# Moving the second normalisation's first half, and the first feed-forward columns, into the last attention group

## The chip, the cores and the metric

The kernel runs on one core of one Trainium2 chip. The metric is device time in microseconds, the median of several runs. Five engines work beside each other: TensorE (PE in the profile; its weight loads are PEld), VectorE (DVE), ScalarE (ACT), GpSimd (POOL) and SyncE (SP), which here issues every DMA. They are ordered by semaphores alone.

## What is computed

Two layers on `x` of 2 x 1024 rows of 512 numbers. Each sublayer normalises its rows first and is added to the stream:

```python
x = x + _L0_attn_ref(_layernorm(x), wq, wk, wv, wo)      # 32 heads, 8 key/value heads of 128, rotary, causal
x = x + _L0_ffn_ref(_layernorm(x), w1, w2, w3)           # silu(x w1') * (x w2'), then w3'; 512 -> 1376 -> 512
x = x + _L1_attn_ref(_layernorm(x), weight, mask)        # x times a weight masked in blocks of 32 x 32
x = x + _L1_ffn_ref(_layernorm(x), A, B, Wr)             # 64 rank-16 experts, the top 16 of them per row
```

`_layernorm` takes mean and variance of a row: `(x - m) / sqrt(v + 1e-5)`. `w1`, `w2`, `w3` are first rounded block by block to 16 levels (nf4): the kernel does this beside attention, a few blocks in each attention group, and stores the result in device memory (`dq1`, `dq2`, `dq3`).

## The kernel before

The 2048 rows are 16 tiles of 128 rows; tiles 0 to 7 are batch 0, tiles 8 to 15 batch 1. The stream stays on chip in `resid` (called `x` in the functions). Every float32 product is made of three matmuls on a high and a low part (`split3`, lines 83 to 87): `hi*hi`, `hi*lo`, `lo*hi`. So whatever TensorE reads is first copied by ScalarE (the high part) and then subtracted by VectorE or GpSimd (the low part).

**Attention** (`phase_attention`) has 16 groups, one for each pair of key/value head and batch, written out by hand for each engine; the order in which the calls stand is the order of the work. The last group, `last_batch`, is head 7 of batch 1. For its last tile TensorE weighs the values with the probabilities (the last `weigh`), VectorE multiplies by the inverse sums (`scale_output`, line 2090), ScalarE copies the high part (line 1535), GpSimd makes the low part (`split_output`, line 603), TensorE multiplies with the output weights in 12 matmuls (`output`, lines 85 to 87), and VectorE adds to the stream (`add_output`, line 2097). In each group VectorE, ScalarE and GpSimd also do the nf4 levels (`nf4_level`, line 2134).

Between two phases all engines meet: each ends its block, and the next one starts when all have.

**Feed-forward** (`phase_ffn`) goes over the 1376 hidden columns in 11 passes `j` of 128 columns; the first pass is written out, passes 1 to 9 are a loop on each engine (`Fori`), pass 10 is written out. SP loads three blocks of the nf4 weights for a pass (lines 2689 to 2693); TensorE turns them (`transpose_w`, line 2749). A pass has four chunks `c` of four tiles: `gate_up(j, c)` makes 24 matmuls (gate and up), ScalarE takes the silu, VectorE multiplies, both split the product, and `down(j, c)` makes 12 matmuls whose results VectorE adds to the stream tile by tile (line 2962). TensorE's order in a pass is chunk 0, chunk 1, down 0, chunk 2, down 1, chunk 3, two turned weights of the next pass, down 2, down 3, the third turned weight.

The second normalisation stands at the start of this phase. VectorE takes row statistics (`row_stats`, line 108, one instruction a tile), makes mean and variance of a group of tiles in seven small steps (`variance`), ScalarE takes the root (line 134), VectorE inverts in six small steps (`invert`). The groups are tiles 0 to 3 and tiles 4 to 15. ScalarE normalises a tile (line 153) into one of two buffers `f_xn`, TensorE turns it with four transposes (line 2739) into bank 6 or 7 of PSUM, ScalarE copies the high part (line 2843), VectorE makes the low part (line 2926). In the first pass the tiles of the next chunk are turned between the matmuls of the present one: a set of four transposes behind every second group of three matmuls. The banks 4 to 7 also take the results of `down`.

Beside this the phase prepares the masked weight: GpSimd turns the mask to float32 (line 2721), VectorE sums it in rows of blocks (line 3003), TensorE sums over partitions (line 2820), VectorE makes keep flags (line 3007), and GpSimd multiplies the weight (line 2725). Before, this stands around the end of pass 0: TensorE waits there for the keep flags before pass 1.

Of the kernel before, what the change touches and what calls it, by code (L numbers as in the profile page):

```python
# [13 lines left out]
F32 = mybir.dt.float32  # L14
# [75 lines left out]
class RowNorm:  # L90

    def __init__(self, ctx, nc, name, groups, stats=None, tmp=None):
        self.groups = groups
        self.stats = stats if stats is not None else ctx.enter_context(nc.sbuf_tensor(name + "_stats", [P, NT, 6], F32))
        self.tmp = tmp if tmp is not None else ctx.enter_context(nc.sbuf_tensor(name + "_tmp", [P, 7, NT], F32))
        self.mean = ctx.enter_context(nc.sbuf_tensor(name + "_mean", [P, NT], F32))
        self.var_eps, self.root = self.tmp[:, 5, :], self.tmp[:, 6, :]
        self.rstd = ctx.enter_context(nc.sbuf_tensor(name + "_rstd", [P, NT], F32))
        self.shift = ctx.enter_context(nc.sbuf_tensor(name + "_shift", [P, NT], F32))
# [5 lines left out]
        self.chain = None  # L105

# [3 lines left out]
    def variance(self, v, nc, n):  # L110
# [5 lines left out]
        v.wait_ge(self.stats_done, s.stop)  # L116
# [39 lines left out]
def phase_attention(nc, x_in, x, ps, ident, ident_bf, causal, xT_dram, wq, wk, wv, wo, cosT, sinT, w1, w2, w3, dq1, dq2, dq3):  # L156

    with ExitStack() as ctx:
# [3 lines left out]
        def sem(name):  # L162
            return ctx.enter_context(nc.semaphore(name))

        xq = sb("a_xq", [P, 2, 2, 2, D], F32R)
# [35 lines left out]
                       probs_even[:, 1, P:P + 7 * NT].rearrange("p (k t) -> p k t", k=7))  # L201
# [129 lines left out]
        with nc.Block() as block:  # L331
            @block.sync
            def _(sp):
# [192 lines left out]

                def last_batch(kv, b):
# [16 lines left out]
                    store_nf4(B * kv + b, 1)  # L544

# [15 lines left out]
            def _(pool):  # L561
# [197 lines left out]

                def last_batch(kv, b):  # L760
# [36 lines left out]
                    split_output(kv, b, 7)  # L797
# [7 lines left out]
            def _(pe):  # L805
# [478 lines left out]

                def last_batch(kv, b):
# [152 lines left out]
                    output(kv, b, 7)  # L1438
# [7 lines left out]
            def _(act):  # L1446
# [446 lines left out]

                def last_batch(kv, b):
# [128 lines left out]
                    split_output(kv, b, 7)  # L2023
# [7 lines left out]
            def _(v):  # L2031
# [466 lines left out]

                def last_batch(kv, b):
# [120 lines left out]
                    invert(kv, b, 7)  # L2620
                    nf4_level(kv, b, 1, 12)
# [3 lines left out]
                    nf4_level(kv, b, 1, 14)  # L2625
                    split_probs(kv, b, 7, 6)
                    split_probs(kv, b, 7, 7)
                    add_output(kv, b, 6)
                    scale_output(kv, b, 7)
# [5 lines left out]
                last_batch(KV - 1, B - 1)  # L2635


def phase_ffn(nc, x, ps, ident, dq1, dq2, dq3, weight, mask, lora_a, router, norm3, m_hi, m_lo, a_raw, r_raw, a_loaded):

    with ExitStack() as ctx:  # L2640
        def sb(name, shape, dt):
# [802 lines left out]
```

## Time and profile before

| | |
|---|---|
| median of 3 runs | 2863.06 us (2862.28 to 2867.45) |
| profiled execution | 2867.08 us, span 2865.3 us |
| TensorE matmul busy | 2759.3 us (96%) |
| VectorE busy | 2007.7 us (70%) |
| ScalarE busy | 1591.0 us (56%) |
| GpSimd busy | 1059.3 us (37%) |
| mean granted TensorE clock | 0.984 |

Attention fills the span up to about 2160 us, feed-forward goes from there to about 2590 us, the last two sublayers take the rest. A busy share is an average over stages; the rows below are of single stages. A timeline row gives start, length, engine, line, operation, tile written and tiles read with their shapes, how many instructions were merged, and in brackets how long the engine was idle before and what released it. A matmul's recorded length overlaps that of the next one, so its pace is read from the starts or from a stage's length. The granted clock is a share of 2.4 GHz: 1.00 is 2.4 GHz, 0.50 is 1.2 GHz.

### The profile page before, as it was taken

How to read it: one execution, taken by the hardware profiler on the slowest of the kernel's cores; microseconds unless marked ns; L12 is line 12 of the kernel's file. 1: busy time of each engine (PE TensorE's matmuls, PEld its weight loads, DVE VectorE, ACT ScalarE, POOL GpSimd, SP SyncE). 2: the span in 40 equal slices, each digit the busy share in tenths (PEclk: the TensorE clock that was granted, in tenths of full speed). 3: DMA queues.
4: the chain of work that ended last, by engine and by line, in shares of the span. 5: the costliest groups of instructions: out<-in, count | busy, mean ns of one | idle time of the engine just before them, and what ended most of it. 6: DMA issues, size and time to landing. Idle time of an engine off the chain costs nothing. (4 is left out here: it accounts for less than half of the span.)

```text
span 2865.3 us, 44407 instructions
## 1 busy us (share of the span) xinstructions
PE 2759.3 (96%) x16426; PEld 2388.4 (83%) x16426; DVE 2007.7 (70%) x3212; ACT 1591.0 (56%) x3229; POOL 1059.3 (37%) x857
## 2 busy tenths in 40 slices
PE   5899999999999999999999999999996999998999
PEld 5788888888888888888888888888875788886998
DVE  5677787877778777777777786877775445457544
ACT  5566766666666666666666666666664111126221
POOL 3245545453555445354545544553520000003000
PEclk8999999999999999999999999999997999999999
DMA  5221313221231223222222322321213000002000
GB/s 205 81 76 45 98 49 82 81 65 50 72 88 44 76 71 91 57 68 68 65 57 68 98 47 72 75 78 53 57 20 87 22 22 22 22 11 59 16 23 23
DMA packets 116246, 176.46 MB, mean 62 GB/s; under 512 B 26001, under 2 KB 66961, under 8 KB 115921
## 3 DMA queue, kind: packets, MB, share of 16 engines
q1 hardware_dynamic: 116048, 173.85, 21.9%
q8 instruction: 122, 2.00, 0.3%
q14 instruction: 76, 0.61, 0.1%
HBM read 151.39 MB, written 22.42 MB: 61 GB/s over the span
## 5 line engine op out<-in xcount | busy, mean ns | idle before, releaser
L1527 ACT CAST a_pT_hi<-ps 128x512 fp32r<-128x512 f32 x576 | 330.9, 586 | 342.1 <-PE ps L863 288.7
L821 PE MATMUL ps<-a_xq,a_w_hi 128*128 128x256 f32 x1536 | 440.0, 286 | 3.4 <-DVE a_w_lo L2153 3.4
L2043 DVE TENSOR_REDUCE a_nmax<-ps 128x1 f32<-128x896 f32 (+7 forms) x512 | 383.7, 752 | 80.3 <-PE ps L853 75.1
L822 PE MATMUL ps<-a_xq,a_w_hi 128*128 128x256 f32 x1536 | 436.9, 284 | 0.0
L823 PE MATMUL ps<-a_xq,a_w_lo 128*128 128x256 f32 x1536 | 436.6, 284 | 0.0
L2053 DVE TENSOR_TENSOR a_pT_lo<-ps,a_pT_hi 128x512 fp32r<-128x512 f32 x576 | 384.4, 684 | 70.8 <-ACT a_pT_hi L1527 68.8
L576 POOL TENSOR_TENSOR a_swapped<-a_swapped,a_sin 128x512 f32<-128x512 f32 (+1 forms) x192 | 220.0, 1146 | 569.3 <-ACT a_swapped L1490 438.6
L821 PEld LDWEIGHTS ps<-a_xq,a_w_hi 128*128 128x128 f32 x1536 | 296.3, 193 | 10.7 <-issue 3.5
L603 POOL TENSOR_TENSOR a_oT_lo<-a_o_raw,a_oT_hi 128x512 fp32r<-128x512 f32 x128 | 177.0, 1383 | 338.8 <-ACT a_oT_hi L1535 338.8
L852 PE MATMUL ps<-a_kT_lo,a_qT_hi 128*128 128x512 f32 (+5 forms) x768 | 301.3, 392 | 0.0
L822 PEld LDWEIGHTS ps<-a_xq,a_w_hi 128*128 128x128 f32 x1536 | 296.4, 193 | 4.9
L1464 ACT ACTIVATE q_sign<-q_val 128x576 bf16<-128x576 f32 x416 | 285.7, 687 | 20.0 <-DVE q_neg L2134 20.0
L823 PEld LDWEIGHTS ps<-a_xq,a_w_lo 128*128 128x128 f32 x1536 | 296.5, 193 | 0.0
L847 PE MATMUL ps<-a_kT_hi,a_qT_hi 128*128 128x512 f32 (+5 forms) x768 | 274.2, 357 | 4.3 <-ACT a_probs_even L1522 3.4
L85 PE MATMUL ps<-a_pT_hi,a_v_hi 128*128 128x512 f32 x576 | 244.4, 424 | 21.1 <-DVE a_pT_lo L2053 21.0
L853 PE MATMUL ps<-a_kT_hi,a_qT_lo 128*128 128x512 f32 (+5 forms) x768 | 262.4, 342 | 0.0
L2134 DVE SCALAR_TENSOR_TENSOR q_pos<-q_sign,q_pos 128x576 f32<-128x576 bf16 x224 | 225.0, 1004 | 13.1 <-ACT q_sign L1464 12.5
L86 PE MATMUL ps<-a_pT_lo,a_v_hi 128*128 128x512 f32 x576 | 229.3, 398 | 0.0
L87 PE MATMUL ps<-a_pT_hi,a_v_lo 128*128 128x512 f32 x576 | 229.0, 398 | 0.0
L1522 ACT ACTIVATE a_probs_odd<-ps,a_nmax 128x256 f32<-128x256 f32 (+3 forms) x256 | 204.0, 798 | 31.4 <-DVE a_nmax L2043 30.4
L1522 ACT ACTIVATE a_probs_even<-ps,a_nmax 128x128 f32<-128x128 f32 (+3 forms) x256 | 177.4, 695 | 75.4 <-DVE a_nmax L2043 68.9
L85 PE MATMUL ps<-a_wo_hi,a_oT_hi 128*128 128x512 f32 x512 | 204.9, 400 | 3.2 <-POOL a_oT_lo L603 3.2
(210 smaller groups left out, 6594.9 us busy)
## 6 DMA issues: line engine op xcount, KB each, us to landing
a_xq<-xT_scratch SPq DMA_DIRECT2D x62, 1024.0 KB, 7.2
a_scale_row<-inv_scratch SPq DMA_DIRECT2D x128, 256.0 KB, 4.6
q_raw<-in_L_ffn_w_dram SPq DMA_DIRECT2D x48, 192.0 KB, 6.8
dq_scratch<-q_deq SPq DMA_DIRECT2D x96, 96.0 KB, 3.4
a_w_raw<-in_L_attn_wq_dram SPq DMA_DIRECT2D x14, 512.0 KB
resid<-in_L_attn_x_dram SPq DMA_DIRECT2D x4, 1024.0 KB, 9.5
a_wo_raw<-in_L_attn_wo_dram SPq DMA_DIRECT2D x8, 512.0 KB, 7.3
a_w_raw<-in_L_attn_wo_dram SPq DMA_DIRECT2D x8, 512.0 KB, 6.1
```

Source lines behind the costliest of these rows:

```text
L85: pe.matmul(out, l_hi, r_hi, start=start, stop=False)
L821: pe.matmul(out, w_hi[:, u, k, cols], x_hi, start=k == 0, stop=False)
L822: pe.matmul(out, w_hi[:, u, k, cols], x_lo, start=False, stop=False)
L823: mm = pe.matmul(out, w_lo[:, u, k, cols], x_hi, start=False, stop=k == KD - 1)
L847: pe.matmul(out, qT_hi[q], kT_hi[:, keys], start=True, stop=False)
L852: pe.matmul(out, qT_hi[q], kT_lo[:, keys], start=False, stop=False)
L853: mm = pe.matmul(out, qT_lo[q], kT_hi[:, keys], start=False, stop=True)
L1464: nc.scalar.activation(nf_sign[:, (half + k) % 2, :], nf_val[:, :], ACT.Sign, bias=-offset, scale=scale) \
L1522: nc.scalar.activation(tile_probs(s, r), scores(s, r), ACT.Exp, bias=nmax[:, s % 2, r:r + 1], accum_out=rsum[:, s % 2, r:r + 1]).then_inc( ...
L1527: nc.scalar.copy(pT_hi[:, ring_slot(t, j), :], ps[:, ring_bank(t, j), :]).then_inc(ring_hi_done, 1)
L2043: nc.vector.tensor_reduce(nmax[:, s % 2, r:r + 1], scores(s, r), mybir.AxisListType.XY, ALU.max, negate=True).then_inc(max_done, 1)
L2053: nc.vector.tensor_tensor(pT_lo[:, m, :], ps[:, ring_bank(t, j), :], pT_hi[:, m, :].bitcast(F32), ALU.subtract).then_inc(ring_free, 1)
```

## The change

1. In the last attention group the tail for tile 7 of batch 1 goes in two halves of two heads each: VectorE (`scale_half`), ScalarE and GpSimd (`split_half`) work on 256 columns instead of 512, and TensorE (`output_halves`) waits for each half.
2. The statistics of tiles 0 to 7, which this group does not write, are taken there (`norm2`), two ahead of the last weightings and six behind the scaling, with their variance, root and inversion, before VectorE's last add. Their results lie in `keep`, which the phases share.
3. SP loads the three weight blocks of pass 0 at the end of attention (`load_ffn`), into the buffer `xq` of attention, which becomes the buffer of the weight blocks.
4. In the feed-forward phase the statistics of tiles 8 to 15 (`n2b`) go between the first splits. ScalarE normalises even tiles, GpSimd odd ones. There are four buffers `xn` (they are the tile `m_mask`, before the mask uses it) and four banks, 4 to 7. TensorE turns weights and tiles by turns, and in pass 0 a tile is turned behind the first and the third group of three matmuls instead of the second and the fourth.
5. The mask's steps move: the reduction to pass 1, behind chunk 2, the sums behind pass 1; only the first write to that bank in pass 2 waits for the keep flags. The mask is loaded into the adapter buffer `a_raw`, which is loaded after the cast.
6. The loops over passes 1 to 9 are written out on TensorE, ScalarE, VectorE and SP.

VectorE's order at the end of attention, before. `a_o_raw` is the scaled output of the last tile, `resid` the stream, L331 and L2921 are the seam between the phases:

```order
L2048 RECIPROCAL a_rinv<-a_rsum 128x4
L2134 SCALAR_TENSOR_TENSOR q_pos<-q_sign,q_pos 128x576
L2053 TENSOR_TENSOR a_pT_lo<-ps,a_pT_hi 128x512 x2
L2134 SCALAR_TENSOR_TENSOR q_pos<-q_sign,q_pos 128x576 x2
L2053 TENSOR_TENSOR a_pT_lo<-ps,a_pT_hi 128x512 x2
L2097 TENSOR_TENSOR resid<-resid,ps 128x512
L2090 TENSOR_TENSOR a_o_raw<-ps,a_scale_row 128x512
L2097 TENSOR_TENSOR resid<-resid,ps 128x512
L331 UNCONDITIONAL_BRANCH
L2921 UNCONDITIONAL_BRANCH
L108 BN_STATS n_stats<-resid 128x6 x4
```

And now, from the scaling on (`a_w_raw` holds the statistics and the intermediate results):

```order
L2553 TENSOR_TENSOR a_o_raw<-ps,a_scale_row 128x256 x2
L114 BN_STATS a_w_raw<-resid 128x6 x6
L125 TENSOR_TENSOR a_w_raw<-a_w_raw 128x8
L126 TENSOR_TENSOR a_w_raw<-a_w_raw 128x8
L128 TENSOR_TENSOR a_w_raw<-a_w_raw 128x8
L129 TENSOR_SCALAR n_mean<-a_w_raw 128x8
L131 SCALAR_TENSOR_TENSOR a_w_raw<-a_w_raw 128x8
L133 SCALAR_TENSOR_TENSOR a_w_raw<-a_w_raw 128x8
L135 TENSOR_SCALAR a_w_raw<-a_w_raw 128x8
```

The six steps of the inversion follow, then the last add to `resid`, then the seam. Two more statistics stand further ahead, one behind the reciprocal and one before the last pair of `a_pT_lo`.

TensorE's first instructions of the feed-forward phase, before (`f_g_raw`, `f_u_raw`, `f_d_raw` are the weight blocks, `f_xn` the normalised tiles):

```order
L2749 MATMUL ps<-ident,f_g_raw 128x128 x4
L2749 MATMUL ps<-ident,f_u_raw 128x128 x4
L2749 MATMUL ps<-ident,f_d_raw 128x128 x4
L2739 MATMUL ps<-ident,f_xn 128x128 x16
L85 MATMUL ps<-f_xT_hi,f_wT_hi 128x512
L86 MATMUL ps<-f_xT_lo,f_wT_hi 128x512
L87 MATMUL ps<-f_xT_hi,f_wT_lo 128x512
L85 MATMUL ps<-f_xT_hi,f_wT_hi 128x512
L86 MATMUL ps<-f_xT_lo,f_wT_hi 128x512
L87 MATMUL ps<-f_xT_hi,f_wT_lo 128x512
L2739 MATMUL ps<-ident,f_xn 128x128 x4
```

And now (`a_xq` holds the weight blocks, `m_mask` the normalised tiles):

```order
L2829 MATMUL ps<-ident,a_xq 128x128 x4
L2819 MATMUL ps<-ident,m_mask 128x128 x4
L2829 MATMUL ps<-ident,a_xq 128x128 x4
L2819 MATMUL ps<-ident,m_mask 128x128 x4
L2829 MATMUL ps<-ident,a_xq 128x128 x4
L2819 MATMUL ps<-ident,m_mask 128x128 x8
L85 MATMUL ps<-f_xT_hi,f_wT_hi 128x512
L86 MATMUL ps<-f_xT_lo,f_wT_hi 128x512
L87 MATMUL ps<-f_xT_hi,f_wT_lo 128x512
L2819 MATMUL ps<-ident,m_mask 128x128 x4
L85 MATMUL ps<-f_xT_hi,f_wT_hi 128x512
```

The same seven sets of four transposes stand ahead of the first gate matmul, in another order; the next tile is turned three matmuls earlier.

ScalarE in the first pass now (`n2b_tmp` is the root of tiles 8 to 15, `f_xT_hi` a copied tile, `f_wT_hi` a copied weight, `f_h_hi` the hidden split):

```order
L140 ACTIVATE n2b_tmp<-n2b_tmp 128x8
L2922 CAST f_xT_hi<-ps 128x4x128 x2
L2917 ACTIVATE m_mask<-resid,n_shift,n_rstd 128x512
L2922 CAST f_xT_hi<-ps 128x4x128 x2
L2917 ACTIVATE m_mask<-resid,n_shift,n_rstd 128x512
L2948 ACT_TABLE_LOAD
L2948 ACTIVATE f_silu<-ps 128x512
L2922 CAST f_xT_hi<-ps 128x4x128 x2
L2917 ACTIVATE m_mask<-resid,n_shift,n_rstd 128x512
L2922 CAST f_xT_hi<-ps 128x4x128 x2
L2917 ACTIVATE m_mask<-resid,n_shift,n_rstd 128x512
L2953 CAST f_h_hi<-f_h 128x512
```

Before, the same stretch held four normalised tiles a chunk, the last of them before the chunk's last two copies:

```order
L153 ACTIVATE f_xn<-resid,n_shift,n_rstd 128x512
L2843 CAST f_xT_hi<-ps 128x4x128
L153 ACTIVATE f_xn<-resid,n_shift,n_rstd 128x512
L2843 CAST f_xT_hi<-ps 128x4x128 x2
L2873 ACT_TABLE_LOAD
L2873 ACTIVATE f_silu<-ps 128x512
L153 ACTIVATE f_xn<-resid,n_shift,n_rstd 128x512 x2
```

Now the root stands ahead of the copies of tiles 4 and 5, and the last normalised tile of chunk 1 stands behind the chunk's last copies, directly ahead of the hidden split.

The core of the diff:

```diff
                 def last_batch(kv, b):            # VectorE
+                    norm2.row_stats(nc, x, 0)
                     nf4_level(kv, b, 1, 12)
 ...
-                    scale_output(kv, b, 7)
+                    scale_half(kv, b, 7, 0)
+                    scale_half(kv, b, 7, 1)
+                    for t in range(2, TB):
+                        norm2.row_stats(nc, x, t)
+                    norm2.variance(v, nc, 0)
+                    norm2.invert(v, nc, 0)
                     add_output(kv, b, 7)
 ...
+                def load_ffn(kv, b):              # SP, the last call of its last group
+                    sp.wait_ge(unit_full, unit_no(kv, b, 3, 2) + 1)
+                    sp.wait_ge(nf_padded, 48)
+                    sp.wait_ge(nf_stored, 48 * 2 * NG)
+                    for k, src in ((0, dq1), (1, dq2)):
+                        sp.dma_start(xq[:, 0, 0, k, :].bitcast(F32), src[0:P * D].rearrange("(p d) -> p d", p=P)) \
+                            .then_inc(f_loaded[k], 16)
 ...
             def _(pool):
+                for t in range(1, NT, 2):
+                    wait_normed(pool, t)
+                    nc.gpsimd.tensor_scalar(xn[:, t % XN, :], x[:, t, :], norm.mean[:, t:t + 1], norm.rstd[:, t:t + 1],
+                                            ALU.subtract, ALU.mult).then_inc(xn_ready[1], 1)
 ...
+                pool.wait_ge(xT_full, NT)
                 nc.gpsimd.tensor_copy(m_f[:, :, :], m_int[:, :, :]).then_inc(m_cast, 1)
 ...
                 def turn_x(c):                    # ScalarE
                     t = PER * c
 ...
+                    for i in range(PER):
+                        split_x(t + i)
+                        if i % 2 == 1 and t + PER + i < NT:
+                            normalize(t + PER + i - 1)
 ...
                 whole(0)                          # TensorE
+                whole(1)
                 pe.wait_ge(m_ones_ready, 1 + P // MASK_BLOCK)
                 pe.wait_ge(m_rows_ready, 1)
-                pe.wait_ge(h_done, NC)
                 pe.matmul(ps[:, BANK_SUMS, 0:KD * MB], m_ones[:, :], ...)
-                pe.wait_ge(m_keep_ready, 1)
-                with pe.Fori(1, LAST) as j:
+                for j in range(2, LAST):
                     whole(j)
 ...
-                measure(0)                        # VectorE, feed-forward
-                norm.invert(v, nc, 0)
-                measure(1)
-                norm.invert(v, nc, 1)
-                for k in range(3):
-                    split_w(0, k)
-                for t in range(2 * PER):
+                norm.row_stats(nc, x, TB)
+                norm.row_stats(nc, x, TB + 1)
+                split_x(0)
+                split_w(0, 0)
+                split_x(1)
+                split_w(0, 1)
+                split_x(2)
+                split_x(3)
+                norm.row_stats(nc, x, TB + 2)
+                split_w(0, 2)
+                for t in range(TB + 3, NT):
+                    norm.row_stats(nc, x, t)
+                norm.variance(v, nc, 0)
+                for t in range(PER, 2 * PER):
                     split_x(t)
+                    if t == PER:
+                        norm.invert(v, nc, 0)
```

## Rows read from the trace of the kernel before

**Rows 1.** Windows: length, busy us (instructions) of the engines, granted clock, DMA share, GB/s.

```profile
2000.00:2150.00 150.00, 143.44 (x860) 121.74 (x859) 111.55 (x164) 93.00 (x193) 63.48 (x51) 0.97 0.16 37
2150.00:2181.50 31.50, 12.78 (x46) 9.23 (x44) 21.07 (x52) 9.98 (x17) 3.82 (x7) 0.64 0.69 190
2181.50:2240.90 59.40, 49.59 (x213) 39.50 (x214) 27.77 (x41) 22.02 (x35) 3.14 (x4) 0.87 0.06 17
2275.00:2547.00 272.00, 272.00 (x1250) 225.91 (x1248) 134.98 (x217) 51.50 (x88) 0.00 (x0) 1.00 0.08 23
```

**Rows 2.** Timeline of the end of attention: start, length, engine, line, operation, idle before.

```profile
2149.21 1.29 SPq L389 DMA_DIRECT2D dq_scratch<-q_deq  x3
2150.81 0.40 PE L87 MATMUL ps<-a_pT_hi,a_v_lo 128*128 128x512 f32 x1
2151.24 1.05 DVE L2090 TENSOR_TENSOR a_o_raw<-ps,a_scale_row 128x512 f32<-128x512 f32 x1 [0.71 <-PE ps L87]
2153.02 1.26 POOL L603 TENSOR_TENSOR a_oT_lo<-a_o_raw,a_oT_hi 128x512 fp32r<-128x512 f32 x1 [3.84 <-ACT a_oT_hi L1535]
2154.43 0.46 PE L85 MATMUL ps<-a_wo_hi,a_oT_hi 128*128 128x512 f32 x1 [3.22 <-POOL a_oT_lo L603]
2159.04 0.69 DVE L2097 TENSOR_TENSOR resid<-resid,ps 128x512 f32<-128x512 f32 x1 [6.75 <-PE ps L87]
```

**Rows 3.** Timeline of the start of the feed-forward phase.

```profile
2160.06 2.47 DVE L108 BATCH_NORM_STATS2 n_stats<-resid 128x6 f32<-128x512 f32 x4 [0.32 <-PEq L331]
2162.56 0.17 DVE L119 TENSOR_TENSOR n_tmp<-n_stats 128x4 f32<-128x4 f32 x1
2162.89 1.11 PE L2749 MATMUL ps<-ident,f_g_raw 128*128 128x128 f32 x4 [3.88 <-DMA f_g_raw<-dq_scratch]
2164.82 0.16 DVE L148 SCALAR_TENSOR_TENSOR n_shift<-n_mean,n_rstd 128x4 f32<-128x4 f32 x1
2171.23 1.89 POOL L2721 CAST m_mask<-m_mask_int 128x2048 f32<-128x2048 int32 x1 [10.32 <-DMA m_w<-in_L_attn_weight_dram]
2172.15 1.01 DVE L119 TENSOR_TENSOR n_tmp<-n_stats 128x12 f32<-128x12 f32 x1
2174.18 1.50 ACT L153 ACTIVATE f_xn<-resid,n_shift,n_rstd 128x512 f32<-128x512 f32 x2
2175.03 1.97 PE L2739 MATMUL ps<-ident,f_xn 128*128 128x128 f32 x8 [8.73 <-ACT f_xn L153]
2175.47 1.88 DVE L2936 TENSOR_TENSOR f_wT_lo<-ps,f_wT_hi 128x512 fp32r<-128x512 f32 x3
2176.18 0.58 ACT L2843 CAST f_xT_hi<-ps 128x512 fp32r<-128x512 f32 x1 [0.50 <-PE ps L2739]
```

**Rows 4.** Windows of the first pass: chunks, a stall, downs, and the start of pass 1.

```profile
2181.50:2191.20 9.70, 9.65 (x40) 7.72 (x40) 2.07 (x3) 3.77 (x6) 0.00 (x0) 0.76 0.09 20
2192.70:2200.40 7.70, 7.53 (x40) 5.96 (x40) 2.76 (x4) 5.60 (x9) 0.00 (x0) 1.00 0.01 2
2200.40:2202.60 2.20, 0.21 (x2) 0.00 (x0) 1.33 (x3) 1.95 (x4) 0.00 (x0) 1.00 0.00 0
2202.60:2207.10 4.50, 4.49 (x13) 3.54 (x14) 2.59 (x4) 1.05 (x2) 0.00 (x0) 0.62 0.00 0
2207.10:2214.30 7.20, 7.20 (x41) 5.96 (x39) 2.78 (x5) 3.19 (x5) 0.00 (x0) 1.00 0.00 0
2221.00:2230.10 9.10, 9.10 (x45) 7.38 (x43) 3.56 (x5) 2.19 (x4) 0.00 (x0) 1.00 0.00 1
2237.90:2244.30 6.40, 6.38 (x15) 5.01 (x16) 0.00 (x0) 0.60 (x1) 3.92 (x4) 0.51 0.18 57
```

**Rows 5.** Timeline of TensorE at three places: end of pass 0, starts of passes 1, 2.

```profile
2231.71 0.47 PE L85 MATMUL ps<-f_wT_hi,f_h_hi 128*128 128x512 f32 x1 [1.49 <-DVE resid L2962]
2237.91 0.79 PE L85 MATMUL ps<-f_xT_hi,f_wT_hi 128*128 128x512 f32 x1 [2.62 <-DVE m_keep L3007]
2274.46 0.60 PE L2749 MATMUL ps<-ident,f_d_raw 128*128 128x128 f32 x4
```

More of the change, by code:

```diff
@@ L90, with __init__ @@
 class RowNorm:
-    def __init__(self, ctx, nc, name, groups, stats=None, tmp=None):
+    def __init__(self, ctx, nc, name, groups, stats=None, tmp=None, keep=None):
         self.groups = groups
[L94 to L99, printed above, removed]
+        self.mean, self.rstd, self.shift = keep if keep is not None else \
+            [ctx.enter_context(nc.sbuf_tensor(name + part, [P, NT], F32)) for part in ("_mean", "_rstd", "_shift")]
         self.stats_done = ctx.enter_context(nc.semaphore(name + "_stats_done"))
@@ L105, in __init__, with place @@
         self.chain = None
+        self.base = groups[0][0]
+        if stats is None:
+            stats = ctx.enter_context(nc.sbuf_tensor(name + "_stats", [P, NT, 6], F32))
+            tmp = ctx.enter_context(nc.sbuf_tensor(name + "_tmp", [P, 7, NT], F32))
+        if stats is not False:
+            self.place(stats, tmp)
+    def place(self, stats, tmp):
+        self.stats, self.tmp = stats, tmp
+        self.var_eps, self.root = self.tmp[:, 5, :], self.tmp[:, 6, :]
     def row_stats(self, nc, x, t):
@@ L1283, in batch, with output_halves @@
                     weigh(kv, b, 7, 7)
+                def output_halves(kv, b, t):
+                    for r in range(REP):
+                        if r % 2 == 0:
+                            pe.wait_ge(oT_ready, tile_no(kv, b, t) + r // 2 + 1)
+                        q = slice(r * P, (r + 1) * P)
+                        mm = split3(pe, ps[:, bank_y(t), :], oT_hi[:, q], oT_lo[:, q], wo_hi[:, r, :], wo_lo[:, r, :],
+                                    r == 0, r == REP - 1)
+                    mm.then_inc(y_full, 1)
                 def last_batch(kv, b):
@@ L1892, in batch, with split_half @@
                     split_output(kv, b, 7)
+                def split_half(kv, b, t, half):
+                    n = tile_no(kv, b, t)
+                    q = slice(2 * P * half, 2 * P * (half + 1))
+                    act.wait_ge(o_scaled, n + half + 1)
+                    if half == 0:
+                        act.wait_ge(y_full, n)
+                    nc.scalar.copy(oT_hi[:, q], o_raw[:, q]).then_inc(oT_hi_done, 1)
                 def last_batch(kv, b):
@@ L2635, in _, with phase_ffn @@
                 last_batch(KV - 1, B - 1)
-def phase_ffn(nc, x, ps, ident, dq1, dq2, dq3, weight, mask, lora_a, router, norm3, m_hi, m_lo, a_raw, r_raw, a_loaded):
+def phase_ffn(nc, x, xq, keep, norm2, loaded, ps, ident, dq1, dq2, dq3, weight, mask, lora_a, router, norm3, m_hi, m_lo, a_raw, r_raw, a_loaded):
     with ExitStack() as ctx:
@@ L2901, in _ @@
                     split_w(1, k)
-                with act.Fori(1, LAST) as j:
+                for j in range(1, LAST):
                     chunk(j, 0)
@@ L3001, in _ @@
                 chunk(0, 3)
[L3002 to L3004 removed]
                 rest(0)
[L3006 to L3009 removed]
+                for j in range(1, LAST):
                     chunk(j, 0)
@@ L3403, in program @@
             a_loaded = late.enter_context(nc.semaphore("e_a_loaded"))
-            phase_ffn(nc, resid, ps, ident, dq1, dq2, dq3, weight, mask, lora_a, router, norm3, m_hi, m_lo, a_raw, r_raw, a_loaded)
-            phase_masked_and_lora(nc, resid, ps, ident, norm3, m_hi, m_lo, a_raw, r_raw, lora_b, out)
+            phase_ffn(nc, resid, xq, keep, norm2, f_loaded, ps, ident, dq1, dq2, dq3, weight, mask, lora_a, router, norm3, m_hi, m_lo, a_raw, r_raw, a_loaded)
+            phase_masked_and_lora(nc, resid, xq, ps, ident, norm3, m_hi, m_lo, a_raw, r_raw, lora_b, out)
 def rope_tables():
```

171 lines of the change are left out of this document (102 added, 69 removed).

## Prediction

> **What bounds the kernel now.** I read the coarse windows first, then the timeline around the seam between attention and feed-forward, then windows cut at the stages of the first feed-forward pass. Before the seam and after it TensorE is the bound: it is busy 143 of 150 us up to 2150 us, and 272.0 of 272 us over eight passes from 2275 us, so 34.0 us a pass [rows 1]. Between them it is not: 12.8 of 31.5 us busy at a mean granted clock of 0.64, then 49.6 of 59.4 us at 0.87 [rows 1]. Whatever this change is worth lies between 2151 us and the end of the second pass, whose last transposes start at 2274.46 us [rows 5]; behind that point a pass keeps its matmuls and TensorE has no gap to close.
>
> The tail is a relay. The last weighting matmul starts at 2150.81; VectorE scales (1.05 us), ScalarE copies, GpSimd subtracts (1.26 us), TensorE has waited 3.22 us when its output starts at 2154.43, and VectorE adds the result at 2159.04 [rows 2]. At the start of the feed-forward block VectorE begins 0.33 us behind the end of that add (2159.73 to 2160.06); TensorE waits 3.88 us for the first weights and then 8.73 us for the first normalised tile, since ScalarE comes to it only behind the root of the other twelve tiles [rows 3]. The first gate matmul runs at 2181.5. The first pass then has stalls of 1.5, 2.2, again 2.2 (2221.0 less a down of 4.5 is 2216.5, where chunk 2 ended at 2214.3) and 1.5 us, stretches at the low level of the clock (1.2 GHz, granted 0.5) that make 12 down matmuls last 4.5 us, and last the wait for the mask, 2.62 us, with a low-clock stretch of 6.4 us for 15 matmuls behind it, 0.427 each [rows 4, 5]. At the high level (2.4 GHz) a matmul takes 0.227 and a set of four transposes 0.44: a chunk of 24 and four sets is 7.2, a pass of 144 and three sets 34.0 [rows 1, 4].
>
> **The change, part by part.** All sums are made in the profiled execution, 2867.08 us with a span of 2865.3; it was 4.0 us longer than the median of 2863.06, and I take the difference off the median.
>
> *Tail.* VectorE's new chain from 2151.24: two half scalings, 1.05 together and some 0.05 for the second start, 1.1; six statistics at 2.47/4 = 0.62, 3.7; mean, variance, ScalarE's root and inversion 2.42 for four tiles (2162.56 to 2164.98; a step takes 0.16 to 0.17 for one column a tile, so eight tiles cost hardly more); the add 0.69; the seam 0.33. Sum 8.2, so the block begins at 2159.5 instead of 2160.06: gain 0.6. TensorE is covered by it: with halves the relay is about 0.55 + 0.45 + 0.7 = 1.7 us (half of rows 2, with a start each), so output runs from 2153.1 and, even at the low clock, 4.6 us to 2157.7, before VectorE asks for it at 2158.5. Thus the halves are worth nothing of their own; without VectorE's chain they would bring 1.5 us. Of the two statistics put ahead of the last weightings (0.62 each) the second is covered by TensorE's 12 output matmuls for the tile before; the first has no such cover in the order, so the two cost between 0 and 0.6, with the cover gone 1.2; I take 0. The table load for the root falls into ScalarE's wait. The weight loads now stand on SP behind the last store (issued by 2150.5, rows 2): if store and load each take what the load took before (at most 2.9 us from 2160.0 to 2162.89), the weights are there by about 2157.6, before 2159.5. SP has nothing queued behind them but the seam. Uncovered, each microsecond late is one lost.
>
> *Start of the block.* B = 2159.5. TensorE has seven sets of four transposes; eight took 1.97 at the low clock, which I assume as it was idle, so 0.9 a set: the last is drained at B + 6.6. Its inputs come in time: ScalarE's tiles 0 and 2 at B + 0.8 and B + 1.5 (two in 1.50). GpSimd's normalise of 512 columns is not in the trace. From below: 2048 columns cast in 1.89, so 0.47; from above: two tensors subtracted, 1.26. I take 1.05, nearer the second because two scalars are read beside the tile; tile 3 is then there at B + 2.2 (B + 2.6 at the top bound), where TensorE wants it at B + 5.5. Behind the last transposes ScalarE's copy 0.58, VectorE's 1.88/3 to 0.69, and 0.15: the first gate matmul at B + 8.0 = 2167.5 instead of 2181.5. Gain so far 14.0.
>
> *Chunk 0.* Matmuls 9.7 us as before (mean clock 0.76), to 2177.2. Chunk 1 must wait for tile 7, and its road is now: VectorE's six statistics and a weight split, 4.4 (to 2171.8); the parts of that 2.42, variance 1.0, root 0.25; ScalarE, which stands at that root, then copies tile 4 (0.58); VectorE's 0.69 and the inversion 1.2 (2175.5); ScalarE normalises tile 8 (0.8), copies 6 and 7 (1.1); VectorE 0.69. Chunk 1 starts at 2178.2 instead of 2192.7: gain 14.5. Were the clock high from B, chunk 0 would end by 2174 and this road would still hold the start near 2177.
>
> *Chunks 1 and 2.* 7.2 us each at full clock. The last transposes now have three matmuls behind them (0.7 us less stall); but in chunk 1 ScalarE normalises tile 14 between the last copy and the hidden split (0.8 more). So the stall is 2.3 (was 2.2), the low clock follows as it did, and the first down ends at 2178.2 + 7.2 + 2.3 + 4.5 = 2192.2: gain 14.9. In chunk 2 no tile is normalised: stall 1.5. Behind a stall of 1.5 the clock stayed at 1.00 (chunk 1, rows 4), so the down takes 2.7: end 2203.6, was 2221.0. Gain 17.4.
>
> *The mask.* The 9.1 us to 2230.1 stay. VectorE's reduction leaves, with it 1.5 to 1.6 of stall and the two sum matmuls (0.3): gain 19.3. The 2.6 wait and the low clock behind it (6.4 for what needs 3.4) go: gain 25.0. The sums return behind the second pass: 0.3 back. In that pass the reduction lies beside 5.4 us of gate matmuls on a VectorE that is busy 135 of 272 us; the keep flags are asked for only a chunk later. GpSimd's cast waits for the 16th tile and only the masking stands behind it, which the last pass uses; SP's adapter loads behind the cast are for the phase after. Uncovered, the reduction would cost its old 1.5. What is late next: ScalarE in the first pass.
>
> *Unrolled passes.* A pass shows no gap at its loop ends (272.0 of 272.0), so nothing is gained; chunk 3 of the first pass, written out already, has the same pace. From above: attention is code in line too, and if all its idle time (6.6 of 150 us, rows 1) were code that comes late, a pass would lose 1.5 us and nine passes 13.5. From below 0. I take 0, as chunk 3 shows it.
>
> **Sum: 24.7 us**; 2863.06 - 24.7 = 2838.4.
>
> One price is missing in this sum. VectorE's step of 12 columns took 1.01 us where its like took 0.17; it began while GpSimd's cast ran and ended with it [rows 3]. The Trainium skill (SBUF — State Buffer, Who interferes with whom) says that a VectorE instruction with two SBUF inputs and a GpSimd instruction reading SBUF exclude each other for a whole instruction; the trace agrees, with that 1.01. By the rule the change brings up to one GpSimd normalise (1.05) into each of VectorE's chains, and the sum would be 22.6. In my times GpSimd is done before the variance steps (B + 7 against B + 12.3), so I leave it out.
>
> **Rivals.**
> 1. *The clock stays low longer.* TensorE is thinly used from 2151 to 2167; before, after such a stretch, it was granted 0.76 on the mean of chunk 0's 9.7 us, which is 4.7 us at 0.50. If chunk 1 too ran at 1.2 GHz: 24 matmuls at 0.427 and four sets at 0.9 make 13.8 instead of 7.2, 6.6 more; gain 18.1, 2845. If chunk 2 as well: 2850. Against: in chunk 0 the clock recovered under the same use.
> 2. *The clock holds.* No low stretch in the first down (1.8 less), and the block's transposes at the high level, with chunk 1 at 2177: gain 27.7, 2835. For it: denser work before each stall. Against: 2.2 us of stall brought the drop both times.
> 3. *Slower: code fetch of nine unrolled passes.* TensorE gets over 1100 more instruction rows in line. It decides from 24.7/9 = 2.7 us of stall per pass; at 3.5 a pass the kernel takes 2870. For it: more code than before. Against: attention is written out too and keeps TensorE at 143 of 150 us. The Trainium skill (Runtime: NRT & Kernel Launch, Instruction fetch mechanics) says the opposite, that fetch runs ahead in sequence and a taken branch breaks it; no row shows such a break in the loop.
> 4. *The seam does not move work.* VectorE's add stands behind the chain; if the statistics or root met waits I do not see, the block would begin later, by perhaps 3 us: 2841, in the range. That the gain vanishes (within 0.2%, 5.7 us, about what a measurement here can tell from no change) would take 19 us of new waits.
>
> **Chances.** Forecast (gain 22 to 27) 0.66; rival 1 0.14; rival 2 0.13; no change 0.03; slower 0.04. Faster is then 0.93. The range goes from rival 2 less 2 us for the spread of runs, 2833, to rival 1's first form and 2 us, 2847.
>
> **What would show it.** Right: the block's first instructions near 2159.5, first gate matmul 8 us behind them, chunk 1 some 10.7 us later with ScalarE's copy and VectorE's split as releaser, one low-clock down instead of two, no stall behind the first pass, passes of 34.0 us unchanged, the second pass's last transposes near 2250. Wrong: passes longer than 34.1 us; a wait of TensorE for a GpSimd tile or the weights; VectorE's small steps near 1 us; granted clock of 0.50 through chunk 1.

## The result and the profile after

The changed kernel takes 2831.16 us (median of 4 runs, 2830.83 to 2834.03) beside 2864.73 (2862.28 to 2867.45) of the kernel before: a ratio of 0.9887, 95% interval 0.9875 to 0.9899, or 33.6 us less. The forecast was 24.7 us less, 2838.4 in a range of 2833 to 2847: the direction was right, but the gain was larger than any case reckoned with. The profiled execution took 2830.83 us, its span is 2829.1; before, 2867.08 and 2865.3. The spans differ by 36.2 us, and three reference points split them:

| | before | after | difference |
|---|---|---|---|
| start of the last weighing matmul of attention (call it W) [rows 2] | 2150.81 | 2139.62 | 11.2 |
| W to the last transposes of pass 1 [rows 5], with the sums that follow them after the change | 123.65 | 98.1 | 25.6 |
| from there to the end | 590.8 | 591.4 | -0.6 |

The middle row is the stretch that the prediction costed, and it came out within 1 us of the sum. The first row is a stretch in which it expected nothing. Windows of the kernel after, with the columns of [rows 1]: the end of attention, W to the first gate matmul, the rest of pass 0, eight passes.

```profile
1990.00:2139.60 149.60, 142.80 (x861) 121.71 (x861) 113.47 (x165) 92.64 (x193) 63.93 (x51) 0.98 0.15 38
2139.60:2154.90 15.30, 8.70 (x43) 5.99 (x41) 12.54 (x31) 8.74 (x15) 8.08 (x6) 0.89 0.55 181
2154.90:2203.30 48.40, 41.66 (x200) 33.53 (x201) 29.13 (x55) 16.46 (x29) 12.36 (x11) 0.96 0.07 22
2237.60:2509.60 272.00, 272.00 (x1249) 225.74 (x1248) 134.51 (x217) 51.49 (x88) 4.08 (x4) 1.00 0.08 24
```

The start is 15.3 us long instead of 30.7, at a mean granted clock of 0.89 instead of 0.64, and the eight passes are as before. The timeline of the kernel after from W on, as in [rows 2, 3]:

```profile
2139.62 0.40 PE L87 MATMUL ps<-a_pT_hi,a_v_lo 128*128 128x512 f32 x1
2140.06 1.11 DVE L2553 TENSOR_TENSOR a_o_raw<-ps,a_scale_row 128x256 f32<-128x256 f32 x2 [0.73 <-PE ps L87]
2141.09 3.65 DVE L114 BATCH_NORM_STATS2 a_w_raw<-resid 128x6 f32<-128x512 f32 x6
2142.05 0.47 PE L85 MATMUL ps<-a_wo_hi,a_oT_hi 128*128 128x512 f32 x1 [2.02 <-POOL a_oT_lo L783]
2147.20 0.68 DVE L2143 TENSOR_TENSOR resid<-resid,ps 128x512 f32<-128x512 f32 x1
2148.21 0.63 PE L2829 MATMUL ps<-ident,a_xq 128*128 128x128 f32 x4 [1.79 <-PEq L339]
2148.24 8.24 POOL L2792 TENSOR_SCALAR m_mask<-resid,n_mean,n_rstd 128x512 f32<-128x512 f32 x4 [5.65 <-POOLq L339]
2152.43 0.66 PE L2819 MATMUL ps<-ident,m_mask 128*128 128x128 f32 x4 [0.53 <-POOL m_mask L2792]
2154.90 0.47 PE L85 MATMUL ps<-f_xT_hi,f_wT_hi 128*128 128x512 f32 x1 [1.81 <-DVE f_xT_lo L3008]
2165.31 0.47 PE L85 MATMUL ps<-f_xT_hi,f_wT_hi 128*128 128x512 f32 x1 [2.87 <-DVE f_xT_lo L3008]
2174.80 0.50 PE L85 MATMUL ps<-f_wT_hi,f_h_hi 128*128 128x512 f32 x1 [1.92 <-DVE f_h_lo L3029]
2187.07 0.51 PE L85 MATMUL ps<-f_wT_hi,f_h_hi 128*128 128x512 f32 x1 [1.96 <-DVE f_h_lo L3029]
```

VectorE runs its new chain with no gap but 0.28 us for ScalarE's root, and adds the output at its end; TensorE's output, from 2142.05, lies under it. The weights are there when the block starts: no wait for a DMA is left. The 2.62 us for the keep flags [rows 5] are gone.

The other 11.2 us are in attention, whose instructions stand in the same order as before up to its last group. Below are groups of TensorE's matmuls and of its weight loads (PEld) from 300 to 2100 us. A line gives the number, the busy us, the mean ns of one and the idle time before. It is one of the three lines that project x, first in the kernel before, then after:

```profile
L823 PE MATMUL ps<-a_xq,a_w_lo 128*128 128x256 f32 x1336 | 377.5, 283 | 0.0
L823 PEld LDWEIGHTS ps<-a_xq,a_w_lo 128*128 128x128 f32 x1336 | 255.3, 191 | 0.0
```

```profile
L849 PE MATMUL ps<-a_xq,a_w_lo 128*128 128x256 f32 x1337 | 372.5, 279 | 0.0
```

A projection matmul lasts 4 ns less. From start to start they stand 120.3 ns apart before and 117.1 after (means of over 200 neighbours between 1000 and 1100 us). A recorded length overlaps the next matmul, so it is this distance in time that sets the pace. The other matmuls of attention are unchanged (weighing 395 and 395 ns, output 397 and 396). There are 4608 of these (1536 on each of three lines), so 3 ns are 14 us, enough for the 11.2. What the change did there stands in its diff: the three small `keep` arrays, 192 bytes in a partition, are now allocated between `a_xq`, which the projection streams, and the weights that it loads. By the sizes of the arrays, the weights stood 20,480 bytes behind x before, a multiple of 128; after, 20,672.

### The profile page after: what moved, and what is told of

It reads as the page before. It is cut to its first block and busy times, and to the rows that moved or that the text cites. A ratio compares the mean times of both kernels' runs of the same rounds, so it can differ in the third digit from the quotient of the medians.

```text
span 2829.1 us, 43837 instructions
## 1 busy us (share of the span) xinstructions
PE 2737.8 (97%) x16426; PEld 2369.6 (84%) x16426; DVE 2006.2 (71%) x3213; ACT 1585.1 (56%) x3222; POOL 1077.9 (38%) x866
## 5 line engine op out<-in xcount | busy, mean ns | idle before, releaser
L847 PE MATMUL ps<-a_xq,a_w_hi 128*128 128x256 f32 x1536 | 434.6, 283 | 3.4 <-DVE a_w_lo L2199 3.4
L848 PE MATMUL ps<-a_xq,a_w_hi 128*128 128x256 f32 x1536 | 431.6, 281 | 0.0
L849 PE MATMUL ps<-a_xq,a_w_lo 128*128 128x256 f32 x1536 | 430.8, 280 | 0.0
L847 PEld LDWEIGHTS ps<-a_xq,a_w_hi 128*128 128x128 f32 x1536 | 292.0, 190 | 10.6 <-issue 3.6
L848 PEld LDWEIGHTS ps<-a_xq,a_w_hi 128*128 128x128 f32 x1536 | 291.9, 190 | 5.0
```

The lines of the kernel that those rows point to most:

```text
L847: pe.matmul(out, w_hi[:, u, k, cols], x_hi, start=k == 0, stop=False)
L848: pe.matmul(out, w_hi[:, u, k, cols], x_lo, start=False, stop=False)
L849: mm = pe.matmul(out, w_lo[:, u, k, cols], x_hi, start=False, stop=k == KD - 1)
```

## Experiments

Each ratio is to the kernel before, timed beside the run on the same chip; runs that were not timed together are best compared by it. e1, e2, e3 and e4 were timed together, and so were e5 to e8 and e9 to e11.

| run | time, us | ratio, 95% |
|---|---|---|
| e1: before, weights 192 bytes further from x | 2856.45 | 0.9963 (0.9950 to 0.9975) |
| e2: after, distance as before | 2843.91 | 0.9914 (0.9897 to 0.9930) |
| e3, e4: before, 128 and 64 bytes | 2862.35, 2850.71 | one run each |
| e5: after, ScalarE normalises all tiles | 2834.49 | 0.9889 (0.9873 to 0.9906) |
| e6: before, mask moved | 2862.12 | 0.9983 (0.9974 to 0.9993) |
| e7: after, passes in loops | 2832.75 | 0.9884 (0.9868 to 0.9900) |
| e8: after, first half of the norm late | 2839.68 | 0.9908 (0.9891 to 0.9924) |
| e9: after, 64 bytes | 2823.36 | 0.9852 (0.9836 to 0.9868) |
| e10: e9 with 64-byte pads in the later phases | 2835.30 | 0.9895 (0.9879 to 0.9912) |
| e11: e9 with a pad before the keys | 2827.84 | 0.9869 (0.9852 to 0.9885) |
| e12: e9 with 32-byte pads in the feed-forward block | 2833.79 | 0.9883 (0.9866 to 0.9899) |

### Is it the addresses?

The theory is that the projections gain by where their operands stand. The rival is that attention became faster by the changed code or only in one execution. e1, and with two or one of the arrays e3 and e4:

```diff
         xq = sb("a_xq", [P, 2, 2, 2, D], F32R)
+        early = {part: sb("n1" + part, [P, NT], F32) for part in ('_mean', '_rstd', '_shift')}
         w_raw = sb("a_w_raw", [P, KD, 2 * HD], F32)
```

> The kernel before, with one edit: the three 64-byte arrays of the first norm are allocated between the x buffer and the weight buffers of attention, so that everything behind them stands 192 bytes further in SBUF, at the addresses of the kernel after; no instruction is added, removed or moved. Theory A (addresses): the projection matmuls run at 279 to 280 ns instead of 283 to 284, their weight loads at 188 instead of 191, attention ends some 11 us earlier and the kernel takes about 11 us less (2852 to 2855 beside 2863 to 2865). Rival B (the gain of attention comes from the changed code or from the profiled execution): no change within 2 us, matmuls at 283 to 284 ns.

> The kernel before with two of the three arrays between x and weights: a shift of 128 bytes. If the gain hangs on a step of 64 bytes (x and weights on different halves of 128 bytes), matmuls stay at 283 to 284 ns and the time at 2863 to 2865; if any shift off the old distance does it, 279 to 280 ns and about 11 us less.

> The kernel before with one of the three arrays between x and weights: a shift of 64 bytes. Theory A in either form expects 279 to 280 ns and about 2853 us; were 192 bytes in particular needed, 283 to 284 ns and 2863 to 2865.

e2, the opposite edit in the kernel after:

```diff
+        keep = [sb(name, [P, NT], F32) for name in ("n_mean", "n_rstd", "n_shift")]
         xq = sb("a_xq", [P, 2, 2, 2, D], F32R)
-        keep = [sb(name, [P, NT], F32) for name in ("n_mean", "n_rstd", "n_shift")]
```

> The kernel after, with the three small arrays allocated ahead of the x buffer instead of behind it: x buffer and weights both stand 192 bytes further than before, so their distance is again that of the kernel before, and their own addresses are 64 bytes off a multiple of 128. Theory A1 (what counts is how x and weights stand to each other): projection matmuls back at 283 to 284 ns, the kernel 11 us slower than after, about 2842. Theory A2 (what counts is the weights' own address): 279 to 280 ns and about 2831. Rival B (changed code made attention faster, not addresses): 279 to 280 ns and about 2831 too, but then the run with the shift alone shows no gain.

The same group in e1, e3 and e2, the matmuls and their weight loads:

```profile
L824 PE MATMUL ps<-a_xq,a_w_lo 128*128 128x256 f32 x1336 | 372.1, 279 | 0.0
L824 PEld LDWEIGHTS ps<-a_xq,a_w_lo 128*128 128x128 f32 x1336 | 250.7, 188 | 0.0
```

```profile
L824 PE MATMUL ps<-a_xq,a_w_lo 128*128 128x256 f32 x1336 | 376.4, 282 | 0.0
L824 PEld LDWEIGHTS ps<-a_xq,a_w_lo 128*128 128x128 f32 x1336 | 251.7, 188 | 0.0
```

```profile
L849 PE MATMUL ps<-a_xq,a_w_lo 128*128 128x256 f32 x1344 | 380.0, 283 | 0.0
L849 PEld LDWEIGHTS ps<-a_xq,a_w_lo 128*128 128x128 f32 x1344 | 257.0, 191 | 0.0
```

From start to start: 117.1 ns in e1, 115.5 in e4, 119.5 in e3, 120.1 in e2. With no instruction moved e1 gains 0.0037 of the time, 10.6 us; e4 is as fast or faster, e3's one run lies 1.3 us below the fastest of the kernel before beside it, too little to tell. So the step is not "any shift": 64 and 192 bytes help, 128 hardly. In e2 both operands moved by the same 192 bytes, the changed code stayed, and the pace is the old one. The rival falls, and so does the form in which the weights' own address counts: it is how the two stand to each other. (The address of x alone does not count either: e1 left it where it was.)

All fourteen profiles of this case sort by the distance, whichever code they run. From the 577th of the 4608 projection matmuls to W they take:

| weights stand further than before by | profiles | us |
|---|---|---|
| 0 bytes | before, e2, e6 | 1852.1 to 1854.3 |
| 128 | e3 | 1849.3 |
| 192 | after, e1, e5, e7, e8 | 1840.4 to 1843.2 |
| 64 | e4, e9, e10, e11, e12 | 1835.6 to 1838.4 |

So the 11.2 us between two profiles carry an uncertainty of some 2 us. By the timed ratios the distance is worth 10.6 us (e1) or 7.7 us (after's ratio beside that of e2).

e2 is also the change without its accident. Its ratio of 0.9914 is 24.6 us (20 to 29.5); the prediction's sum was 24.7. With an interval of some 10 us the agreement to a tenth is luck; what it shows is that the sum was of the right size.

### The parts that the sum was made of

e6 moves the mask alone, in the kernel before:

```diff
+                        if isinstance(j, int) and j == 2 and bank == BANK_SUMS:
+                            pe.wait_ge(m_keep_ready, 1)
...
                 whole(0)
+                whole(1)
...
                 pe.wait_ge(m_rows_ready, 1)
...
-                pe.wait_ge(m_keep_ready, 1)
-                with pe.Fori(1, LAST) as j:
+                whole(2)
+                with pe.Fori(3, LAST) as j:
...
+                add(1, 1)
                 v.wait_ge(m_cast, 1)
                 nc.vector.tensor_reduce(m_rows[:, :, :], ...
...
+                chunk(1, 3)
```

> The kernel before, with the mask's reduction, its sums and the wait for the keep flags moved behind the second pass, and nothing else. By the prediction's sum this alone is worth 7.2 us (1.6 of stall, 0.3 of sums, 2.6 of wait and 3.0 of low clock, less 0.3 given back): 2856 to 2860 beside 2863 to 2868. Rival (the low clock behind the first pass comes from the stall of its last down and stays): 3.0 less, a gain of 4.

In TensorE's timeline of e6 no row from 2228 to 2266 us has idle time ahead of it; the third weight's transposes, which end a pass, are these two:

```profile
2230.39 0.60 PE L2749 MATMUL ps<-ident,f_d_raw 128*128 128x128 f32 x4
2264.44 0.60 PE L2749 MATMUL ps<-ident,f_d_raw 128*128 128x128 f32 x4
```

Pass 1 takes 34.05 us from the one to the other, where it took 39.9 with the wait and the low clock (2234.53 to 2274.46 before). Counted from the second down (2216.52 before, 2214.12 here), the stretch to the second of these went from 57.9 to 50.3 us: 7.6, where the prediction has 7.5 up to this point. The timed gain is 4.7 us (2.0 to 7.5 by the interval), and the median of 2862.12 misses the expected 2856 to 2860. It is 3.8 us above the profiled execution, the fastest of ten. What the others lost goes with the clock: the four executions up to 2860.34 us have a mean granted clock of 0.985 to 0.987, the six from 2861.85 on one of 0.984 to 0.986. In which stage it fell no profile shows. So the stall, the sums and the wait are gone in this profile, and the low clock of pass 1 with them; that it stays away in every execution is not shown, and the times do not exclude the rival's 4.

e8 puts the norm's first half back to the start of the block:

```diff
-                    for t in range(2, TB):
-                        norm2.row_stats(nc, x, t)
-                    norm2.variance(v, nc, 0)
-                    norm2.invert(v, nc, 0)
                     add_output(kv, b, 7)
...
+                norm2.square_root(act, nc, 0)
...
+                for t in range(TB):
+                    norm2.row_stats(nc, x, t)
+                norm2.variance(v, nc, 0)
+                norm2.invert(v, nc, 0)
                 norm.row_stats(nc, x, TB)
```

> The kernel after, with the second norm's first half (eight statistics, variance, root, inversion) back at the start of the feed-forward block; weights still loaded early, chunk order and the rest as after. Theory A (the early start comes from this chain lying under the last output matmuls): VectorE's add then follows TensorE's output at once, the block starts some 1 us earlier, but its first normalisation waits 7.5 to 8 us for the chain: first gate matmul some 7 us later, 2838 to 2839, and up to 4.7 more if TensorE's clock falls in that wait. Rival (the gain at the start comes from the early weights and from not waiting for the other half's root, the chain is covered either way): within 2 us of 2831.

```profile
2145.10 0.63 PE L2821 MATMUL ps<-ident,a_xq 128*128 128x128 f32 x4 [1.05 <-PEq L337]
2153.38 1.12 PE L2811 MATMUL ps<-ident,m_mask 128*128 128x128 f32 x4 [7.65 <-ACT m_mask L2909]
2160.08 0.77 PE L85 MATMUL ps<-f_xT_hi,f_wT_hi 128*128 128x512 f32 x1 [2.46 <-DVE f_xT_lo L3001]
```

These rows of TensorE's timeline show the chain's price in the open: 7.65 us of wait for the first normalised tile, the first gate matmul at W + 21.5 instead of 15.3, and behind the wait a set of transposes at 1.12 us, the low clock. The two statistics ahead of the last weightings moved with the rest. e8 is 6.9 us slower than e7, which was timed beside it, and 8.5 than after: the chain's place under the last output matmuls is worth about 7 us.

e5 takes GpSimd's tiles away:

```diff
-                for t in range(1, NT, 2):
-                    wait_normed(pool, t)
-                    nc.gpsimd.tensor_scalar(xn[:, t % XN, :], x[:, t, :], ...
...
+                normalize(1)
...
+                normalize(3)
```

> The kernel after, with ScalarE normalising all 16 tiles of the second norm (0.75 us each) and GpSimd none. In the kernel after GpSimd took 2.06 us for a tile and TensorE waited 0.22 and 0.53 us for it. Theory A (the price of a GpSimd tile is hidden, ScalarE is the engine the start waits for): ScalarE's road to the fourth tile grows by two normalisations less what it waits now, first gate matmul 0.5 to 1.5 us later behind the block's start, chunk 1 some 0.8 later, 1 to 3 us slower than after (2832 to 2834). Rival (GpSimd's 2.06 us is what the start waits for): first gate matmul up to 0.8 us earlier, 2830.

The group of GpSimd's normalisations after, and that of ScalarE's in e5 (from 2140 and 2145 us on):

```profile
L2792 POOL TENSOR_SCALAR m_mask<-resid,n_mean,n_rstd 128x512 f32<-128x512 f32 x8 | 16.5, 2073 | 15.3 <-DVE n_shift L154 6.1 <-POOLq L339 5.7 <-PE ps L2819 3.5
```

```profile
L2913 ACT ACTIVATE m_mask<-resid,n_shift,n_rstd 128x512 f32<-128x512 f32 x16 | 12.2, 815 | 3.5 <-PEq L339 2.2 <-DVE n_shift L154 1.4
```

The first gate matmul comes 0.3 us later behind W, chunk 1 1.4, the first down 2.1. The median is 1.7 above that of e7, timed beside it, and 3.3 above after's, and the intervals overlap. That is what the hidden price expects, but the times alone do not settle it: GpSimd's slow tiles cost at most about 1 us of waits and save perhaps 2.

e7 puts the passes back into loops:

```diff
-                for j in range(2, LAST):
+                whole(2)
+                with pe.Fori(3, LAST) as j:
                     whole(j)
```

> The kernel after, with passes 3 to 9 of TensorE, 2 to 9 of ScalarE and 3 to 9 of VectorE and SyncE back in loops instead of written out. Theory A (writing out costs and brings nothing): 2831 within 2 us, a pass of 34.05 us. Rival 1 (the 0.6 us lost behind the second pass is the written-out code): 0.6 faster, a pass of 34.00. Rival 2 (the written-out code hides a loop cost): slower by more than 3 us.

The ratio is the same as after's (0.9884 and 0.9887). Six passes inside the loop, 2307.47 to 2511.55, take 34.01 us each. Written out, a pass takes 34.05 us in the profile of after and 34.00 to 34.01 in those of e2, e5, e8 and e9, so the loop costs nothing that shows. The Trainium skill (Runtime: NRT & Kernel Launch, Instruction fetch mechanics) says that branching breaks sequential prefetch where the target lies outside the two pages held, and names that as a reason to unroll. In this loop the trace shows no such break. The 0.6 us lost behind pass 1 is in e7 too (557.44 us from pass 2's last transposes to the end, in both), so it is not the written-out code; what it is stays open.

### How far does the address effect reach?

e9 has two of the arrays ahead of x and one behind it:

```diff
+        keep = [sb(name, [P, NT], F32) for name in ("n_mean", "n_rstd")]
         xq = sb("a_xq", [P, 2, 2, 2, D], F32R)
-        keep = [sb(name, [P, NT], F32) for name in ("n_mean", "n_rstd", "n_shift")]
+        keep.append(sb("n_shift", [P, NT], F32))
```

> The kernel after, with two of the three small arrays ahead of the x buffer and one behind it: weights 64 bytes further from x than in the kernel before (after: 192). By the profile of the run with the 64-byte shift projection matmuls take 278 ns instead of 279 to 280, and 4608 of them at some 1.2 ns are 5 us: 2826 to 2828. Rival (64 and 192 bytes are the same, the difference was one profile's): 2831 within 2 us.

It takes 2823.36 us (2821.53 to 2825.66), with the projections 115.7 ns apart, below the expected 2826 to 2828, and its interval lies below that of the kernel after: the fastest version here, 1.5% below before. 64 and 192 bytes are not the same. e10, e11 and e12 look for the same elsewhere:

```diff
+        sb("f_pad", [P, 16], F32)
         wT_hi, wT_lo = sb("f_wT_hi", [P, 3, D], F32R), sb("f_wT_lo", [P, 3, D], F32R)
...
+        sb("f_pad2", [P, 16], F32)
         hT_hi, hT_lo = sb("f_h_hi", [P, N], F32R), sb("f_h_lo", [P, N], F32R)
```

> The run with 64 bytes between x and weights, and besides pads of 64 bytes in the feed-forward block (between x and weights, and between weights and the hidden columns) and in the adapter phase (ahead of its x), so that these matmuls too read their two operands 64 bytes off a multiple of 128. Theory A-wide (every three-part matmul gains some 3 ns): some 1400 feed-forward matmuls at 3 ns are 4 us, a pass of 33.6 instead of 34.05 us; adapter matmuls of the masked weight at 393 to 398 instead of 402 to 406 ns. Rival A-narrow (only matmuls of 256 columns, which are shorter than twice a weight load, feel it): passes of 34.05 us, no change beside that run.

> The run with 64 bytes between x and weights, and besides a pad of 64 bytes between queries and keys in attention. A-wide: score matmuls of 384 columns below 338 ns and weight loads of the low keys below 197 ns, 2000 score matmuls at 3 ns are 6 us. A-narrow: no change beside the run without this pad.

> The run with 64 bytes between x and weights in attention, and besides pads of 32 bytes (instead of the 64 that made a pass 0.9 us longer) between x and weights and between weights and hidden columns of the feed-forward block. Theory A (what counts is on which 64 bytes the operands stand; half a step changes nothing): a pass of 34.05 us, 2823 within 2 us. Theory B (the further from a multiple of 128 the slower): half the loss, a pass of 34.5 us, 2828. Theory C (the distance acts in no simple order): a pass outside 34.0 to 34.6. The attention part repeats the run with 64 bytes: 2821 to 2826 if passes stay at 34.05.

The feed-forward group in e9, e10 and e12 (matmuls of 512 columns, 2245 to 2825 us):

```profile
L87 PE MATMUL ps<-f_xT_hi,f_wT_lo 128*128 128x512 f32 x272 | 105.9, 389 | 0.0
```

```profile
L87 PE MATMUL ps<-f_xT_hi,f_wT_lo 128*128 128x512 f32 x272 | 107.3, 395 | 0.0
```

```profile
L87 PE MATMUL ps<-f_xT_hi,f_wT_lo 128*128 128x512 f32 x277 | 109.4, 395 | 0.0
```

Both expected forms fell: the effect reaches these matmuls, with the opposite sign. At a multiple of 128 bytes they stand 226.9 ns apart, 64 or 32 bytes off it 233.2 to 233.4, and a pass takes 34.9 instead of 34.0 us. Over eleven passes that is some 10 us; by the ratios e10 loses 12.3 us to e9 and e12 8.9. Nor did half the distance cost half. Gate and down matmuls lose alike (e10: 233.3 and 233.4), though the block weights are the loaded operand of the first and the streamed one of the second. A run that moves both operands together, as e2 does for the projections, was not made here, so for this block the distance is the likely form and not a shown one. The pad of e10 in the adapter phase brought no gain: the masked-weight matmuls took 411 to 438 ns, where without it they took 406 to 432 in e9 and 397 to 426 in e12.

In e11 the scores hardly moved, and both ways (384 columns from 338 to 335 ns, 448 columns from 362 to 365). Its profiled span is 3.2 us longer than that of e9, and 2.7 of these lie ahead of the 577th projection matmul. That matmul starts at 295.2 to 300.4 us in the fourteen profiles without regard to the change, early where the clock was granted most (0.94 from 57 to 146 us in e10) and late where least (0.87 in e2). So the pad before the keys shows no effect. Why one pair of operands wants to stand on a multiple of 128 bytes and another off it is not settled here.

## Why the prediction was right and where it failed

**The step that failed** ends the first paragraph of what bounds the kernel: "Whatever this change is worth lies between 2151 us and the end of the second pass". It followed from attention's order being unchanged, and took the speed of an unchanged instruction for granted. 11.2 of the 36.2 us lie ahead of it, and e1 and e2 show what they are: three arrays of 64 bytes each, put between two operands. The diff showed that line; no term, bound or rival of the sum was about where tensors stand. In its terms: attention was put at no gain, and it measured 11.2 us by the two profiles and 7.7 to 10.6 by the timed ratios. The other misses are smaller and partly cancel.

**The costed stretch** came out stage by stage. Starts behind W, us; those of e2 stand beside, since its attention is that of before:

| | before | forecast | after | e2 |
|---|---|---|---|---|
| first matmul of the block | 12.1 | 8.7 (block) | 8.6 | 8.6 |
| first gate matmul | 30.7 | 16.7 | 15.3 | 15.3 |
| chunk 1 | 41.9 | 27.4 | 25.7 | 25.7 |
| first down | 51.8 | 36.9 | 35.2 | 35.2 |
| second down | 65.7 | 50.1 | 47.5 | 49.0 |
| last transposes of pass 1 | 123.65 | 98.65 | 97.77 | 99.34 |

- *Tail.* Right: a chain of 8.1 us instead of 8.2, the output hidden under it even at the low clock, weights in time.
- *Start of the block.* The mechanism was right, two sizes were not. GpSimd's tile took 2.07 us, where I took 1.05 and bounded it at 1.26 by the two-tensor subtraction [rows 2]; TensorE waited 0.22 and 0.53 us for it, which was one of the prediction's signs of being wrong. Against that the clock was granted in full here, so seven sets of transposes took less than the 6.6 us reckoned: first gate matmul at B + 6.7, not B + 8.0.
- *Chunk 1.* It waited as forecast for the road through the root, ScalarE's copies and VectorE's splits, and started at B + 17.1 (18.7 forecast, "near 2177" or B + 17.5 were the clock high). The lock that had cost 1.01 us in [rows 3] did not show: VectorE's steps took 0.16 to 0.19, and GpSimd stood idle beside them from 2156.5 to 2162.6.
- *Low clock at the downs.* Missed. The forecast had it at the first and not at the second, whose stall it put 0.7 us shorter because three matmuls follow the last transposes. That saving did not come: the recorded waits were 1.92 and 1.96 us, where before both were 2.00 (2.2 as the prediction counts them). The second down lasted 4.2 to 4.5 us in all nine profiles of the kernel after and its variants, so the low clock followed its stall each time. The first lasted 2.9 us in the profile of after and 4.1 to 5.3 in the other eight. Windows of TensorE at the first and second down, kernel after, then e2 (length, busy us, granted clock, DMA share, GB/s):

```profile
2174.82:2177.62 2.80, 2.80 (x12) 1.00 0.00 0
2186.62:2189.62 3.00, 2.55 (x7) 0.68 0.02 5
```

```profile
2187.88:2190.68 2.80, 2.80 (x10) 0.75 0.00 0
2202.68:2205.68 3.00, 3.00 (x9) 0.54 0.03 5
```

  So rival 2 (the clock holds) was half right in the one profile, at the first down. There the two downs together cost 7.3 us, about the 7.2 reckoned, by luck: in the other eight they cost 8.3 us or more.
- *Mask.* Right: no stall, no wait, no low clock behind pass 0's end; the sums stand behind pass 1 and cost 0.2.
- *Unrolled passes.* Right at zero: e7.
- *A slip in rival 1.* With chunk 2 slow as well, its own terms give 2851.6, not 2850.

The errors inside the stretch (1.4 us early at the first gate matmul, 2.6 at the second down, whose low clock took 1.7 of that back) nearly cancel: 25.6 measured, 24.7 forecast. That the total is so close is partly luck.

## What to carry to other kernels

When a diff adds or moves an allocation, list which tensors behind it change their distance to the operand they are read with, and give that a term with both signs in the range; the check is cheap, since a kernel with nothing but the pad tells it. Compare the mean duration of unchanged instructions before and after first of all: 3 ns on 4608 matmuls were worth about a third of this whole change. And try the pad at each matmul by itself, for what helps one costs another.

## What the runs showed of the hardware

- The pace of a stream of matmuls depends on where stationary and moving operand (the loaded weights and what streams past them) stand in SBUF. For the projections, with 256 columns, it is the distance of the two: 120.3 ns at 20,480 bytes, 119.5 at 128 more, 117.1 at 192 more, 115.5 to 115.7 at 64 more. For the feed-forward matmuls, with 512 columns, it was 226.9 at a multiple of 128 and 233.2 to 233.4 at 32 or 64 bytes off it. The Trainium skill (TensorE: Matmul & The Clock Gate, Step-by-step: what each phase is for) says that loading the next weights takes no read bandwidth from the running matmul; by that alone one would not expect the distance to matter. The measurement decides: it does, by 4% for the projections. What in the chip makes it so is not shown.
- GpSimd's subtract-and-multiply of 128 x 512 with two per-partition scalars takes 2.07 us, more than its subtraction of two tensors of that size (1.26).
- The same code met low-clock stretches at different places in different executions: the block's start, up to the first gate matmul, was granted 1.00 after and in e2, 0.77 in e9.
